# Moving the even steps' low-part subtractions of an attention loop from VectorE to GpSimd

### What does this kernel compute?

```python
h = jnp.maximum(_layernorm(x, axis=-1), 0.0)
x = x + _L0_gnn_ref(h, adj, Wks, Wqs, Wvs, Wo)     # 8 heads, N = 2048, key size 64
h = jnp.maximum(_layernorm(x, axis=-1), 0.0)
x = x + _L1_gnn_ref(h, adj, W, b)                  # normalised adjacency @ h, then W

# inside _L0_gnn_ref, for each head:
scores = jnp.einsum('hqk,hmk->hqm', q, k) * kd ** (-0.5)
scores = scores + IDENTITY_BIAS * eye - MASK_VAL * (1.0 - adj)
att = jax.nn.softmax(scores, axis=-1)
return jnp.einsum('hqm,hmk,hko->qo', att, v, Wo)
```

### Which lines change?

All subtractions on one engine.

GpSimd makes the low part of every step. VectorE makes none; its waits for `hi_done` go with them, and those who wait for a low part (the exponential two steps on, and `weigh`) count GpSimd's semaphore alone.

```diff
-    def pool_step(s):
-        return s % 2 == 1
-
     def lo_count(h, s):
-        mine = sum(pool_step(k) for k in range(s + 1))
-        total = sum(pool_step(k) for k in range(ST))
-        return h * (ST - total) + (s + 1 - mine), h * total + mine
+        return h * ST + s + 1
...
-                    if pool_step(s):
-                        pool.wait_ge(hi_done, h * ST + s + 1)
-                        g.tensor_tensor(prob_lo(s), prob(s), prob_hi(s), ALU.subtract).then_inc(lo_pool, 1)
+                    pool.wait_ge(hi_done, h * ST + s + 1)
+                    g.tensor_tensor(prob_lo(s), prob(s), prob_hi(s), ALU.subtract).then_inc(lo_pool, 1)
...
                         ps = s - 2 if s >= 2 else s - 2 + ST
-                        dve_n, pool_n = lo_count(h if s >= 2 else h - 1, ps)
-                        if pool_step(ps):
-                            act.wait_ge(lo_pool, pool_n)
-                        else:
-                            act.wait_ge(lo_dve, dve_n)
+                        act.wait_ge(lo_pool, lo_count(h if s >= 2 else h - 1, ps))
...
-                def low(hh, st):
-                    if not pool_step(st):
-                        dve.wait_ge(hi_done, hh * ST + st + 1)
-                        v.tensor_tensor(prob_lo(st), prob(st), prob_hi(st), ALU.subtract).then_inc(lo_dve, 1)
-
...
-                    if s >= 1:
-                        low(h, s - 1)
...
-                low(h, ST - 1)
...
-                dve_n, pool_n = lo_count(h, s)
-                if a == 0 and pool_step(s):
-                    pe.wait_ge(lo_pool, pool_n)
-                elif a == 0:
-                    pe.wait_ge(lo_dve, dve_n)
+                if a == 0:
+                    pe.wait_ge(lo_pool, lo_count(h, s))
```

More of the change, by code:

```diff
@@ L303, in adj_preln_kernel @@
         hi_done = sem("hi_done")
-        lo_dve = sem("lo_dve")
         lo_pool = sem("lo_pool")
@@ L526, in _ @@
             block_roots(0, 0, 2)
-            dve_n, pool_n = lo_count(H - 1, ST - 1)
-            act.wait_ge(lo_dve, dve_n)
-            act.wait_ge(lo_pool, pool_n)
+            act.wait_ge(lo_pool, lo_count(H - 1, ST - 1))
             normalise(0, 0)
```

### Where does the old version spend its time?

The page is one execution under the profiler, slowest core; times in us unless marked ns, Lnnn a source line. Parts: engine busy times, 40 slices in busy tenths (PEclk is TensorE's granted clock), DMA queues, the critical chain, the costliest instruction groups (busy, mean ns, idle before and its releaser), DMA issues.

```text
span 965.1 us, 21910 instructions
## 1 busy us (share of the span) xinstructions
PE 859.3 (89%) x8038; PEld 519.1 (54%) x8164; DVE 768.7 (80%) x1776; ACT 622.6 (65%) x617; POOL 304.4 (32%) x155
## 2 busy tenths in 40 slices
PE   2677899989998999899989998899999998987898
PEld 2434455555555555555555555455555565765455
DVE  7899988888888888778887887888888866788522
ACT  5677477757775777467756774677567786764310
POOL 0000234323332443233433342333333344543100
PEclk9789999999999999999999999999999998999999
DMA  9887123303330333023312340133123330000001
GB/s 283 312 293 311 45 98 115 123 19 110 110 130 5 109 111 126 9 88 110 119 37 88 110 132 26 67 131 110 46 71 127 110 127 2 1 1 2 1 22 65
DMA packets 34506, 94.12 MB, mean 98 GB/s; under 512 B 8928, under 2 KB 15968, under 8 KB 32352
## 3 DMA queue, kind: packets, MB, share of 16 engines
q1 hardware_dynamic: 34400, 92.68, 28.5%
HBM read 82.18 MB, written 10.49 MB: 96 GB/s over the span
## 4 chain that ended last, share of the span: by engine, by line
issue 41%; POOL 22%; PE 13%; DVE 3%; ACT 2%; POOLq 0%; ACTq 0%; DVEq 0%
POOL work L412 22%; PE aux_ps L1065 2%; PE scores_ps L1111 2%; PE scores_ps L1130 1%; PE acc_ps L1111 1%; PE aux_ps L1111 1%; PE acc_ps L1020 1%; PE scores_ps L1001 1%; PE scores_ps L1002 1%; PE scores_ps L1003 1%; PE aux_ps L1053 1%; PE acc_ps L1022 1%; ACT work L490 1%; ACT work L486 1%; DVE hT L769 0%
## 5 line engine op out<-in xcount | busy, mean ns | idle before, releaser
L412 POOL TENSOR_TENSOR work<-work 128x1024 f16<-128x1024 f32 x128 | 278.8, 2178 | 446.6 <-ACT work L490 446.6
L486 ACT ACTIVATE work<-scores_ps 128x1024 f32<-128x1024 f32 x256 | 262.1, 1024 | 216.6 <-PE scores_ps L1003 132.6
L660 DVE CUSTOM_DVE_ANT_0 junk<-aux_ps,mask_row 128x512 bf16<-128x512 f32 x464 | 301.7, 687 | 59.9 <-PE aux_ps L955 54.8
L490 ACT ACTIVATE work<-work 128x1024 f16<-128x1024 f32 x256 | 271.0, 1058 | 24.4 <-ACT work L486 1.4
L1020 PE MATMUL acc_ps<-values,work 128*128 128x129 f16 x2048 | 222.4, 223 | 8.8 <-DVE o_sum L717 6.7
L1022 PE MATMUL acc_ps<-values,work 128*128 128x65 f16 x2048 | 214.7, 195 | 0.0
L1020 PEld LDWEIGHTS acc_ps<-values,work 128*128 128x128 f16 x2048 | 188.8, 99 | 35.3 <-issue 9.7
L1001 PE MATMUL scores_ps<-packs 128*128 128x512 f16 x512 | 196.5, 384 | 10.1 <-issue 6.0
L1022 PEld LDWEIGHTS acc_ps<-values,work 128*128 128x128 f16 x2048 | 185.2, 99 | 28.7 <-issue 1.4
L1002 PE MATMUL scores_ps<-packs 65*128 65x512 f16 x512 | 197.0, 385 | 0.0
L955 PE MATMUL aux_ps<-packs 128*128 128x512 f16 x512 | 168.7, 386 | 31.6 <-DVE cmax L660 24.8
(11 more groups left out here) (130 smaller groups left out, 710.9 us busy)
## 6 DMA issues: line engine op xcount, KB each, us to landing
mask_row<-mask_rows SPq DMA_DIRECT2D x112, 512.0 KB, 3.3
heads_out<-in_adj_dram SPq DMA_DIRECT2D x16, 1024.0 KB, 7.9
mask_rows<-packs SPq DMA_DIRECT2D x12, 512.0 KB, 5.0
work<-in_x_dram SPq DMA_DIRECT2D x4, 512.0 KB, 5.5
mask_rows<-mask_row SPq DMA_DIRECT2D x4, 512.0 KB, 6.8
packs<-in_x_dram SPq DMA_DIRECT2D x1, 2048.0 KB, 9.7
out_dram<-packs SPq DMA_DIRECT2D x16, 128.0 KB, 1.7
work<-in_L_gnn_Wqs_dram SPq DMA_DIRECT2D x2, 256.0 KB, 6.4
```

Source lines behind the costliest of these rows:

```text
L412: g.tensor_tensor(prob_lo(s), prob(s), prob_hi(s), ALU.subtract).then_inc(lo_pool, 1)
L486: a.activation(prob(s), sc_flat(s), ACT.Exp).then_inc(exp_done, 1)
L490: a.activation(prob_hi(s), prob(s), ACT.Copy).then_inc(hi_done, 1)
L660: v.tensor_tensor_reduce(out=junk[:, c * QB:(c + 1) * QB], in0=aux_ps[:, c, :], in1=rows[:, quarter * QB:(quarter + 1) * QB], scale=1.0, s ...
```

### How fast was the old version?

| what | value |
|---|---|
| median of 3 runs (lowest to highest) | 966.35 us (964.21 to 968.5) |
| profiled execution: its own time beside its span | 964.21 to 968.5 us (the runs; none is listed for it alone), span 965.1 us |
| TensorE (PE) busy | 859.3 us (89%) |
| VectorE (DVE) busy | 768.7 us (80%) |
| ScalarE (ACT) busy | 622.6 us (65%) |
| GpSimd (POOL) busy | 304.4 us (32%) |

### What happened to the run time?

Change in run time: +2.7%.

| what | before | after |
|---|---|---|
| median of 4 runs (lowest to highest) | 965.69 us (964.21 to 968.5) | 991.93 us (990.16 to 992.45) |
| ratio, 95% interval | | 1.0266 (1.0245 to 1.0287) |
| span of the profiled execution | 965.1 us | 988.3 us |
| busy TensorE / VectorE | 859.3 / 768.7 us | 859.9 / 692.9 us |
| busy ScalarE / GpSimd | 622.6 / 304.4 us | 622.3 / 580.2 us |

The account below looks back on a forecast made before the run. It took TensorE as the busiest engine in the head loop, held up by VectorE's drains and subtractions in one order. Terms of -15, -18 and +5 us sum to -28 us, giving 938 us, 8 times in 10 between 916 and 961 us.

Parts of the forecast that it names:

- the sum itself at the head starts: At head changes: GpSimd would start the late subtractions at once, booked as a gain of 15 us.
- The change takes 157 us off VectorE.: On VectorE: 128 subtractions of 1.23 us, 157 us, go; GpSimd gets 128 more of 2.18 us.
- ScalarE's 25.9 us of waits for VectorE's subtraction at head changes: At head changes, 7 places: the waits should shrink; some 60% counted as reaching the end, 15 us gained.
- Drain waits of 89.1 us on TensorE's weight loads: TensorE's waits for row-maximum drains: a fifth, 18 us, gained with VectorE's subtractions gone from between the drains.
- The longer GpSimd subtraction in the round of a `prob` buffer: Exponential, rounding and subtraction in the head loop: 4.3 us a round against 6.0 us for two steps, mostly off the path.
- GpSimd's order in the last head: Last head: GpSimd also makes low parts of the outputs, which may hold up an exponential; 5 us charged.
- The rival: GpSimd and VectorE slow each other down on SBUF: Head loop: subtractions of 3.0 us instead of 2.18, 0.1 us more per step, about 990 us; chance of slower 0.12.

### Why was the prediction wrong?

The main cause of the measured outcome: GpSimd's subtraction and two kinds of VectorE instructions that work on SBUF alone, the copies that pack the next head's operands and the multiplication of a head's outputs, do not run side by side. The change put GpSimd's subtractions beside them at the starts of heads 0 to 6 and around step 19 of their 32 steps. Copies of 0.42 us took up to 2.26 us, and TensorE stood waiting for what VectorE does behind them: 25.7 us for the evacuation of the weighted sums, 6.7 before. Between steps 3 and 6 heads 0 to 6 grew by 17.1 us in all, between steps 19 and 21 by 12.7 us. Moving only the subtractions of steps 0 and 2 of each head took 985.28 us, 22.5 us more than the kernel before beside it, of the change's 26 us; two useless GpSimd subtractions per head at these places, with no low part moved, cost 39 us (1001.96 us).

The step that failed is the sum itself at the head starts: it booked 15 us of gain there, and charged nothing for GpSimd's subtractions running beside VectorE's other work. There the kernel lost 17.1 us, and another 12.7 us around step 19, for which the sum had no term.

- *The change takes 157 us off VectorE.* It did, but VectorE's busy time fell by only 75.8 us (768.7 to 692.9). Its six packing copies, 42.3 us before, took 83.1 us after, and the multiplication 34.8 in place of 25.7 us. Under the busy digits that looks like work; it is waiting, at the places where VectorE sets the pace.
- *ScalarE's 25.9 us of waits for VectorE's subtraction at head changes would shrink, and 15 us of it reach the end.* The wait vanished, and the time grew. The step took the late subtraction as the cost, while the cost was the queue of VectorE work in which it stood. TensorE waited there for the same queue before, 15.9 us for the values that VectorE makes behind the evacuation; lengthened by the collisions, the queue made ScalarE wait 180.0 us for scores, 132.6 before. The kernel with the subtractions of steps 0, 2, 10, 18 and 26 kept on VectorE, and the last head as it was, had the whole 25.9 us of this wait and still took 955.01 us against 962.74, so its gain did not come from there.
- *Drain waits of 89.1 us on TensorE's weight loads, for the row maxima that VectorE reads out of PSUM, would give 18 us.* They fell to 63.8 us, and the stretches outside the head starts and step 19 did become 10.8 us shorter over heads 0 to 6. The direction was right and the size too large. In the middle of a head, away from the evacuations, the steps after the change come mostly at a steady 2.44 us, or 2.87 us where TensorE fills the auxiliary tile for two row-maximum jobs; before, they took mostly 2.4 to 3.0 us, so there was little idle time to win.
- *The longer GpSimd subtraction in the round of a `prob` buffer, 4.3 us against two steps of 6.0 us, is off the path.* This held: ScalarE waited 7.3 us for GpSimd in the whole run, although the steps were shorter than assumed.
- *GpSimd's order in the last head costs 5 us.* The last head and what follows grew by 6.0 us, close to it. But VectorE's restoring of the mask, again SBUF alone, grew from 1027 to 1265 ns a piece there; how much is that and how much GpSimd's order was not separated, so the agreement may be luck.
- *The rival: GpSimd and VectorE slow each other down on SBUF, 990 us, with a chance of 0.12.* This is what happened, at 992 us, but not as priced, and the nearness of the number is luck: GpSimd's subtraction kept its 2.17 us on average where 3.0 us was assumed, and the delay fell on VectorE's short copies. The trace before held the warning: eight of the 32 multiplications took 1.4 us or more in place of 0.42 us, six of them 2.1 us at the starts of heads. The one at 303.01 us ran beside a GpSimd subtraction from 302.73 to 304.85 us, and right behind it, at 305.05 us, began a subtraction that ScalarE waited 3.65 us for. Some 1.7 us of each of these six waits, an estimate from 2.12 and 0.42 us, was thus a collision already, counted as gain to come.

The page of the Trainium skill "SBUF — State Buffer", section "Who interferes with whom", states the rule: VectorE and GpSimd share one pair of ports under an exclusive lock held for the whole instruction, and VectorE needs it for copies in a two-port mode and for instructions with two SBUF inputs. The trace agrees: a copy of 0.42 us took 2.25 us beside one subtraction and ended 0.3 us behind it.

TensorE's clock, too, was lower behind a stall. In the windows view (busy us of TensorE, its weight load, VectorE, ScalarE, GpSimd, then granted clock, DMA share, GB/s) of the kernel after:

```profile
388.00:484.00 96.00, 86.20 (x837) 51.85 (x850) 67.96 (x159) 62.07 (x61) 64.57 (x31) 0.96 0.25 81
```

and before:

```profile
388.00:484.00 96.00, 90.17 (x873) 53.25 (x887) 80.21 (x183) 64.28 (x62) 32.64 (x16) 0.97 0.25 84
```

TensorE's busy time in the same stretch is 4.0 us lower, and its mean granted clock 0.96 in place of 0.97. Behind a wait of 2.88 us for the evacuation, which ended at 310.62 us, score matmuls took 0.63 us in place of 0.38 us; the granted clock from 311 to 314 us was 0.50, the lower of the two levels, 1.2 in place of 2.4 GHz. Over the whole profiled executions the mean granted clock was 0.970 before and 0.964 after, which is 58 and 71 us at the lower level. An estimate from these: TensorE lost at most half of the 13 us between them, some 7 of the 23 us by which the profiled execution grew.

### What carries over to other kernels?

Before moving elementwise work from VectorE to GpSimd, look up what VectorE runs at the moment when the moved work will start: here copies and two-input instructions on SBUF alone were stretched to about the length of GpSimd's instruction (0.42 to 2.25 us), drains from PSUM were not (687 and 688 ns). In the same order on one engine two such instructions cannot collide, and that alone can be worth more than the time moved: five of 32 steps kept on VectorE (and the last head as it was) turned +2.7% into -1.1%, a part of which was clock. A wait at the end of an engine's queue is no gain to book until the queue ahead of it is shown to get shorter.

### What did the runs show of the hardware?

- The engines took turns, one instruction each: with two GpSimd subtractions back to back (4.65 us), two copies took 2.25 and 2.26 us and ended some 0.3 us behind one subtraction each, while a copy that met no subtraction took 0.42 us. GpSimd can be the one that is held: in the kernel before, its subtraction began at 296.12 us, inside VectorE's from 295.37 us on, and took 2.46 us in place of 2.12.
- VectorE instructions with an operand in PSUM were not held up by GpSimd, busy 555 us in subtractions: the addition of `acc_ps` and `o_lo` took 424 ns in both kernels, the row-maximum drain 687 before and 688 ns after. The multiplication of two SBUF operands of the same size took 424 ns at least and 2099 ns at most after.
- Not every instruction on SBUF alone was held up: VectorE's batch-norm statistics, which read one SBUF tile, took 427 to 429 ns each in the changed kernel, nine of the 16 wholly within a GpSimd subtraction.
- The loser hardly shows in the waits: the held instruction counts as busy, so a collision is found by a group's mean duration beside its shortest (1225 ns beside 422 ns for one of the copies), not by its releaser.
